# Linear-attention block: attention sums normalised between 32x32 block transpositions on VectorE, and the attention loop's orders and engine split changed

### Which function is being tuned?

```
mod = silu(c) @ wmod                 # six rows per sequence: sa, ca, ga, sb, cb, gb
h = layernorm(x) * (1 + ca) + sa
x = x + ga * attention(h)            # 16 heads, second-order feature map, causal sums
h = layernorm(x) * (1 + cb) + sb
x = x + gb * experts(h)              # 8 experts; each takes the 512 tokens of highest probability
```

### Which lines change?

What each part does:

- *Division*: the two PE transpositions (L1128, L1135), the ACT copy (L610) and the added constant (L762) go. `y_out` writes `y_t` in an order that puts 32 rows of a head pair beside each other and adds the constant through `csum`. `y_norm` is four DVE instructions: a 32x32 block transposition of 128x512 (`y_s`), the reciprocal, the multiplication (`y_n`, both inputs now in SBUF), and a block transposition of 128x256 straight into `y_d`, of which there are two now. The rows of Wo are permuted on the host to suit.
- *Engine split*: `normalise1` moves from DVE (four 128x128 instructions) to POOL (two 128x512 instructions, `xc1` and `xn1`). The `k_copy` of group 0 and the odd half of the values move from DVE to ACT. `k_copy` of group 1 stays on DVE.
- *Orders*: all five engines. The division of sequence 0 stands at the head of the next unit on DVE; `to_h2_t` of sequence 1 moves into the next unit; `residual_add` of sequence 1 stands ahead of `modulate2` of sequence 0 on POOL.
- *End*: for the last sequence `residual_add` and `modulate2` are done on DVE, its Wo product, turned `h2` and logits lie in bank 0 instead of `B_PO`, and SP's extra waits go.

The core of the diff:

```diff
             def y_norm(v, bb):
+
                 n = 2 * v + bb
-                tok = ps[:, B_PO, :].rearrange("p (g r) -> p g r", g=16)
-                eng.wait_ge(s_ya, n + 1)
-                nc.vector.tensor_scalar(den[:, :, :], tok[:, :, HD:2 * HD + 2:HD + 1], EPS_DEN, None, ALU.add)\
-                    .then_inc(s_den, 1)
-                eng.wait_ge(s_den, n + 1)
-                nc.vector.reciprocal(rec[:, :, :], den[:, :, :]).then_inc(s_rec, 1)
+                eng.wait_ge(s_yt, 4 * v + 3 + bb)
+                nc.vector.transpose(y_s[:, :, :].rearrange("p g r -> p (g r)"),
+                                    y_t[bb][:, :, :, :].rearrange("p b q k -> p (b q k)")).then_inc(s_ys, 1)
+                eng.wait_ge(s_ys, n + 1)
+                nc.vector.reciprocal(rec[:, :, :], y_s[:, :, HD:2 * HD + 2:HD + 1]).then_inc(s_rec, 1)
                 eng.wait_ge(s_rec, n + 1)
...
+                eng.wait_ge(s_yn, n + 1)
+                wait(eng, s_at, n - 1)
+                nc.vector.transpose(y_d[bb][:, :], y_n[:, :, :, :].rearrange("p g a d -> p (g a d)")).then_inc(s_yd, 1)
...
+            def normalise1(u, par):
+
+                eng.wait_ge(s_rs1, u + 1)
+                wait(eng, s_htp, u)
+                per_token = lambda t: t.unsqueeze(2).broadcast_to([P, UT, D])
+                nc.gpsimd.tensor_tensor(xc1[:, :, :], xall[:, bass.ds(u * UT, UT), :], per_token(mom1[par][:, :, 0]),
+                                        ALU.subtract).then_inc(s_xc1, 1)
+                eng.wait_ge(s_xc1, u + 1)
+                k = nc.gpsimd.tensor_tensor(xn1[:, :, :], xc1[:, :, :], per_token(rstd1[par][:, :]), ALU.mult)
+                k.then_inc(s_xn1, 1)
...
+            def k_copy(u, par):
+
+                eng.wait_ge(s_kp, 2 * u + 1)
+                eng.wait_ge(s_hm, 3)
+                src = ps[:, B_FR, :].rearrange("p (b k) -> p b k", k=BK)
+                for h in range(2):
+                    k = nc.scalar.activation(k_bd[par][0][:, :, h, :], src, ACT.Copy, scale=head_m[:, h:h + 1])
+                k.then_inc(s_k[0], 1)
...
+            def project_out(v, bb, bank=B_PO):
+
+                eng.wait_ge(s_yd, 2 * v + bb + 1)
+                if bb == 0:
+                    eng.wait_ge(s_lg, 2 * v + 1)
+                elif bank == B_PO:
                     eng.wait_ge(s_ga, 2 * v + 1)
...
+            def last_residual(v):
+
+                eng.wait_ge(s_x1o[1], 16 * v + 16)
+                eng.wait_ge(s_ga, 2 * v + 2)
+                nc.vector.tensor_tensor(x1[1][:, :, :], gated[:, :, :], xall[:, v * UT + 2:v * UT + 4, :], ALU.add)\
+                    .then_inc(s_x1l, 1)
...
+            to_h2_t(v - 1, 1)
             route(v - 1, 1)
-            to_y_token(v, 0)
             weighted(v, 1, 1, 1)
-            for bb in range(2):
-                if bb:
-                    to_y_token(v, bb)
-                to_y_d(v, bb)
-                project_out(v, bb)
-            for bb in range(2):
-                to_h2_t(v, bb, 2 * v + 2)
-                route(v, bb)
+            project_out(v, 0)
+            eng.wait_ge(s_sq, 6 * UNITS)
+            project_out(v, 1, T_BANK)
+            to_h2_t(v, 0, True)
+            route(v, 0)
+            to_h2_t(v, 1, True)
+            route(v, 1, T_BANK)
```

More of the change, by code:

```diff
@@ L853, in unit @@
                 v = u - 1
-                if not first:
-                    if not (isinstance(u, int) and u == 1):
-                        logits(v - 1, 1)
                 if isinstance(u, int) and u == 1:
@@ L859, in unit @@
                     eng.wait_ge(s_wb, 48)
[L860 to L861 removed]
+                if not first:
+                    y_out(4 * v + 2, 0, 1)
+                    y_norm(v, 0)
                 mask_2(u, 0)
+                k_copy(u, par)
+                if not first and not (isinstance(u, int) and u == 1):
+                    logits(v - 1, 1)
+                if first:
+                    mod_rows()
+                mask_first(u, 0, 0)
                 if not first:
                     y_out(4 * v + 3, 1, 1)
[L865 to L867 removed]
                     gate(v, 0)
[L869 to L872 removed]
                     y_norm(v, 1)
@@ L875, in unit @@
                 mask_first(u, 0, 1)
+                if not first:
+                    gate(v, 1)
+                    normalise2(v, 0)
                 y_out(4 * u, 0, 0)
                 if not first:
-                    normalise2(v, 0)
+                    moments2(v, 1)
                 mask_2(u, 1)
+                mask_first(u, 1, 0)
+                if not first:
+                    normalise2(v, 1)
                 y_out(4 * u + 1, 1, 0)
+                if not first:
+                    logits(v, 0)
                 if not (isinstance(u, int) and u >= UNITS - 2):
@@ L884, in unit @@
                     moments1(u + 2, par)
-                if not first:
-                    gate(v, 1)
-                    moments2(v, 1)
-                mask_first(u, 1, 0)
-                if not first:
-                    normalise2(v, 1)
-                if not last:
-                    k_copy(u + 1, 0, 1 - par)
-                if not first:
-                    logits(v, 0)
                 mask_first(u, 1, 1)
-                y_out(4 * u + 2, 0, 1)
-                if not last:
-                    v_odd(u + 1, 1 - par)
             units(eng, unit)
@@ L1177, in unit @@
                 v = u - 1
+                later = not first and not (isinstance(u, int) and u == 1)
                 if isinstance(u, int) and u == 1:
```

311 lines of the change are left out of this document (154 added, 157 removed).

### What did one profiled run look like?

How to read it: one execution, slowest core, us unless ns; L and a number is a source line. 1 busy time by engine, 2 the same in 40 slices (tenths; PEclk the granted TensorE clock), 3 DMA queues, 4 the chain that set the end, 5 groups by cost and what they waited for, 6 DMA issues and landing times.

```text
span 386.9 us, 8295 instructions
## 1 busy us (share of the span) xinstructions
PE 264.5 (68%) x3171; PEld 190.6 (49%) x3171; DVE 211.1 (55%) x715; ACT 154.4 (40%) x215; POOL 156.9 (41%) x209
## 2 busy tenths in 40 slices
PE   1879888889898898989875343324299987668000
PEld 1446666666566675667553232223166655645000
DVE  5566778867688776787664256666804222122100
ACT  5347554665645656455640044320043432022000
POOL 4104352350613406142241600000776888886661
PEclk9989999999999999999988565555579999699655
DMA  7507010010000100001010299940342433332321
GB/s 215 140 4 326 4 35 26 16 42 15 30 14 14 41 14 27 15 27 32 14 43 15 54 242 135 219 57 2 98 114 34 74 73 55 53 74 27 27 27 14
DMA packets 30543, 24.08 MB, mean 62 GB/s; under 512 B 6368, under 2 KB 27184, under 8 KB 30128
## 3 DMA queue, kind: packets, MB, share of 16 engines
q0 software_dynamic: 6848, 9.06, 15.0%
q1 hardware_dynamic: 23664, 14.59, 12.9%
HBM read 15.11 MB, written 8.54 MB: 61 GB/s over the span
## 4 chain that ended last, share of the span: by engine, by line
PE 27%; DVE 22%; POOL 21%; issue 12%; DMA 7%; ACT 7%; SPq 1%; DVEq 0%; POOLq 0%; ACTq 0%
POOL out_y L541 12%; PE ps L1115 6%; PE ps L1086 5%; POOL area L531 3%; DVE area L722 3%; ACT area L668 3%; ACT wgt L594 3%; DMA out_y<-o_sb,idx 3%; DMA modb<-mod_rows 2%; PE ps L1061 2%; DVE low L1001 2%; DMA wv_sb<-in_wv 2%; PE ps L1303 2%; PE ps L1157 2%; PE ps L1254 2%
## 5 line engine op out<-in xcount | busy, mean ns | idle before, releaser
L594 ACT ACTIVATE wgt<-ps 128x1024 f32<-128x1024 f32 x64 | 62.9, 1023 | 48.1 <-PE ps L1086 48.1
L541 POOL DMA_INDIRECT out_y<-o_sb,idx x32 | 50.5, 1578 | 18.5 <-issue 8.5
L531 POOL DMA_INDIRECT area<-token_rows,idx x32 | 31.0, 968 | 58.1 <-DVE idx L1014 48.7
L1115 PE MATMUL ps<-wgt,v_bd 128*32 128x259 f32 (+3 forms) x1024 | 44.1, 315 | 13.5 <-DVE y_t L754 8.3
L1086 PE MATMUL ps<-area 32*128 32x64 f32 (+3 forms) x1024 | 50.2, 321 | 3.4 <-ACT wgt L594 1.7
L1086 PEld LDWEIGHTS ps<-area 32*128 32x128 f32 x1024 | 42.2, 184 | 17.2 <-ACT wgt L594 10.5
L1115 PEld LDWEIGHTS ps<-wgt,v_bd 128*32 128x32 f32 x1024 | 30.6, 113 | 25.6 <-DVE y_t L754 9.8
L679 ACT ACTIVATE area<-ps,b_sb 128x512 f32<-128x512 f32 x32 | 21.9, 687 | 48.8 <-PE ps L1303 48.8
L482 POOL TENSOR_TENSOR x<-gated,xall 128x256 f32<-128x256 f32 x16 | 11.6, 726 | 66.9 <-DVE gated L775 66.9
L738 DVE SCALAR_TENSOR_TENSOR wgt<-wgt,mask 128x512 f32<-128x512 f32 x32 | 23.7, 739 | 21.9 <-ACT wgt L594 21.9
L1313 PE MATMUL ps<-modb,area 128*128 128x128 f32 x256 | 31.9, 285 | 2.1 <-ACT area L679 2.1
(11 more groups left out here) (175 smaller groups left out, 442.8 us busy)
## 6 DMA issues: line engine op xcount, KB each, us to landing
modb<-mod_rows SPq DMA_DIRECT2D x3, 1024.0 KB, 7.5
out_y<-x SPq DMA_DIRECT2D x16, 128.0 KB, 1.8
token_rows<-h SPq DMA_DIRECT2D x16, 128.0 KB, 1.9
token_rows<-gb_mod POOLq DMA_DIRECT2D x1, 2048.0 KB, 27.9
xall<-in_w SPq DMA_DIRECT2D x1, 2048.0 KB, 24.3
modb<-in_w SPq DMA_DIRECT2D x8, 256.0 KB, 16.7
xall<-in_x SPq DMA_DIRECT2D x2, 768.0 KB, 8.4
xall<-in_x SPq DMA_DIRECT2D x2, 256.0 KB, 4.9
```

Source lines behind the costliest of these rows:

```text
L531: eng.indirect_dma_start(out=xg[e % 4][:, j, :], out_offset=None, in_=rows[:, :], in_offset=bass.IndirectOffsetOnAxis(ap=idx[:, e, j:j + 1 ...
L541: eng.indirect_dma_start(out=out[:, :], out_offset=bass.IndirectOffsetOnAxis(ap=idx[:, e, j:j + 1].bitcast(u32), axis=0), in_=o_sb[e % 2][ ...
L594: k = nc.scalar.activation(wgt[bb][:, 2 * half:2 * half + 2, :, 0:256], ps[:, 2 * half:2 * half + 2, :].rearrange("p c (a q) -> p c a q", ...
L1115: k = mm(ps[32 * cc:32 * cc + 32, B_PV, j * BK:SEQ + (3 if j < 3 else 0)], v_bd[par][:, 4 * bb + j, 4 * qd + cc, :], blocks[j][:, cc, :], ...
```

### What were the times without the change?

| what | us |
|---|---|
| median of three runs | 391.67 |
| the profiled execution, its own time | 388.7 |
| span of the profiled execution | 386.9 |
| start, to the first scores | 17.2 |
| attention loop, first scores to the last `weighted` inside it | 184.5 |
| from there to the last logits | 20.5 |
| routing search and experts | 164.8 |

### What was predicted before the run?

No engine is full; a ring of waits sets each unit, with PE close behind. Six units -14.8, last unit -3.1, end -3.0, start +0.3: 388.7 - 20.6 = 368.1, at the median 371 us, range 359 to 384.

### Faster or slower?

The kernel now needs 7.0% less time.

The changed kernel takes 364.8 us (median of four runs, 364.18 to 365.13) against 392.01 us of the kernel before in runs beside them: a ratio of 0.930, 95% interval 0.927 to 0.933. The forecast was 371 within 359 to 384. The profiled execution took 365.13 us, its span is 363.4 us.

What follows compares the result with a forecast made beforehand.

Steps and rivals of the forecast that it cites:

- rival A: Loop units: POOL and DVE collisions miss and PE is the limit; unit 20.0 us, total 363; chance 0.20.
- the loop: Six units from 37.70 to 179.70: 142.0 us now, 127.2 at 21.2 each, so -14.8.
- the last unit: Unit after the six, without next unit's projections, k copy and POOL block: 21.95 to 18.8 us, -3.1.
- the rest: Search and experts, the last 164.80 us: not edited by the change, carried over unchanged.
- the end: From last sums to last logits: loses PE transpositions, copies and a POOL round trip; 20.45 to 17.4 us, -3.0.
- the start: Before the units: POOL instructions replace DVE work, partly hidden by the weight wait; +0.3 us, between -0.5 and +1.4.
- the 3.0 that were added at the end: Whole launch: the profiled execution lay 3.0 us under the runs' median, so 3.0 was added to 368.1.
- the ring through VectorE: Chain of waits setting each unit: DVE 9.8, then 1.45, 4.2, 2.2, 3.05, plus handovers; 21.2 us.
- The block by POOL: Unit's head: POOL's two-input work holds up DVE's multiplication or mask_2; 0.85 us per unit, between 0 and 2.5.
- The dozen handovers: Between instructions along a unit's chain of waits: about a dozen at 0.04 us, raising 20.7 to 21.2.
- VectorE's sum: DVE busy time in a loop unit: work removed less transpositions added, falling from 18.0 to about 16.7 us.
- rival C: Division: block transpositions run slowly, a pair 5.6 us and not 1.1; 72 us more, total 443; chance 0.05.

Runs made afterwards that it cites:

- dve_more: Changed kernel with the 128x512 block transposition done a second time on VectorE, into a tile nothing reads: 375.6 us.
- pe_less: Changed kernel without the third key block in the attention sums, so less PE work and part of the sums left out: 365.2 us.
- split_dve: Changed kernel with the group 0 copies of k and the odd half of the values back on VectorE: 376.5 us.
- act_norm_early: Changed kernel with normalise1 moved to ScalarE and the gb_mod store issued in unit 1 instead of at the end: 370.4 us.
- norm1_dve: Changed kernel with normalise1 back on VectorE at its old place ahead of mask_2: 365.7 us.
- before_again: The kernel before, unedited, profiled once more: span 392.4 us.
- the ladder: Unit lengths step by step: kernel before 23.81 us, with the new division alone 24.42, with the new orders 22.36, with the engine split 20.05.

### Why was the prediction right or wrong?

The time lies in the stated range, but under the forecast's own range of 366 to 376 and nearer to rival A's 363. Errors cancelled in part: the loop came out 7.2 better than forecast and the last unit 0.5, the rest 2.9, the end 1.3 and the start 0.6 worse. What is left of the miss is mostly the 3.0 that were added at the end.

*Right*: that the ring through VectorE sets the unit, and by which stretches. dve_more, pe_less and split_dve show it, and the ring's five stretches can be read in the trace: VectorE 98.99 to 108.22, 9.2 (forecast 9.8); Wo product and scores 1.4 (1.45); squares and scores 4.4 (4.2); `h2`, `q` and `k` copies 2.0 (2.2); two squares and the mask 3.1 (3.05). Not drawn was the path through POOL's `rstd` and the moments that is level with the last squares.

*Mis-sized*: the unit, 20.0 and not 21.2 over the six units, so the loop gave 22.05 and not 14.8. Two terms of the ring carry 0.8 of the 1.2 a unit. The block by POOL was taken at 0.85 and costs 0.57. The dozen handovers, 0.5, mostly aren't there: where nothing is waited for, the next record begins before the last one ends (101.69 + 0.45 ends at 102.14, the mask starts at 102.06). The rest is VectorE's other records, 0.3 less than summed. That the unit came out at rival A's 20.0 is chance: the collisions did not miss, and PE is not the limit.

*VectorE's sum* was forecast to fall to 16.7 and stayed at 18.15. The transpositions came in as taken, 0.71 and 0.45 a pair (1.15 for 1.1; rival C, 5.6, is out, and so is the estimate of 0.8 worked out from the rate in the Trainium skill's "Vector Engine (DVE) Microarchitecture Reference", section on the reshape front-end). What was not counted in that sum are mostly the stretched neighbours: both `mask_2` +0.3 each, one `y_n` +0.3, one pair of `xn` 1.0 for 0.6.

*PE* fell by 1.44 to 19.65 (1.7 to 19.4 forecast), *ScalarE* rose to 14.9 (14.5), *POOL* to 11.0 (10.8), its new instructions taking 1.04 and 1.10 (1.26).

*The end* gave 1.7 for 3.0. Of the missing 1.3, 1.0 is one row pair that I didn't look for, VectorE and POOL:

```profile
190.63 1.65 DVE L822 TENSOR_SCALAR xn<-x,mom,rstd 128x128 f32<-128x128 f32 x2 [1.89 <-POOL rstd L479]
...
190.55 1.71 POOL L549 DMA_DIRECT2D token_rows<-gb_mod  x1
```

While POOL issues the big store VectorE is held up as by a POOL instruction; with the store elsewhere (act_norm_early) the pair takes 0.60.

*The start* cost 0.9 for 0.3: norm1_dve shows that POOL's `normalise1` alone costs 1.0 up to the first scores. The first unit took as long as before (20.59 for 20.54), both at a granted clock of 0.92.

*The rest*: "wrong if the search or the experts change by more than 2 us" was met in the first two traces, and before_again shows that the profile of before was the odd one. Of the 3.0 us between it and the median, which I carried as a constant, 2.5 are this.

The prediction gave the division no share of its own. By the ladder it has none: alone it loses 0.6 a unit. What it does is to take its work off PE and bank `B_PO`, on which the new orders stand; that this is its share of the gain is argued, not shown.

### What carries over to other kernels?

Find the ring before counting busy time: 0.87 us less on the busiest engine gave nothing, 1.40 more on the second-busiest cost all of it. And price a cut on the ring by its row: what was forecast as 0.75 was 0.46. Moving work from the fullest engine to one on the ring was slower here until orders and engine split followed, so price the parts together. Before moving a large transfer to "a quiet place", ask what else travels on the DMA engines there: stores, their issue, and perhaps code.

### What did the runs show of the hardware that I had not expected?

- A block transposition of float32 takes about as long as a plain VectorE instruction of its width: 0.71 us for 128x512 (the mask 0.69), 0.45 for 128x256 (the multiplication 0.42).
- A two-input VectorE instruction that starts just behind a GpSimd one is stretched by nearly the rest of it (1.50 for 0.68 beside 1.04). Two normalisations beside GpSimd's DMA issue were stretched too (1.65 for 0.60 beside 1.71).
- Beside a 2 MB store, PE stood still for 5.4 us without any wait in its program; the cause is not shown.
- Two executions of one kernel can differ by 2.5 us in one wait, and a single profile doesn't tell which of the two it is.
